# Spreading routing weights over the partitions by a broadcast transfer in place of selection matmuls, with the first routed expert two slots later and small operands padded

### Which function is being tuned?

```python
def _L0_ffn_ref(hidden_states, router_w, w_gate, w_up, w_down, ws_gate, ws_up, ws_down):
    TOP_K = 6
    B, S, D = hidden_states.shape                  # 128, 128, 256
    x = hidden_states.reshape(-1, D)
    scores = jax.nn.softmax(x @ router_w, axis=-1)             # 8 experts
    topk_w, topk_idx = jax.lax.top_k(scores, TOP_K)
    g = jnp.einsum('td,edf->etf', x, w_gate)
    u = jnp.einsum('td,edf->etf', x, w_up)
    f_all = jnp.einsum('etf,efd->ted', jax.nn.silu(g) * u, w_down)
    picked = jnp.take_along_axis(f_all, topk_idx[:, :, None], axis=1)
    y = jnp.sum(picked * topk_w[:, :, None], axis=1).reshape(B, S, D)
    return y + _glu_mlp(hidden_states, ws_gate, ws_up, ws_down)
h = embed(x)
h = h + attn(layernorm(h))
h = h + _L0_ffn_ref(layernorm(h), ...)
```

### What does the change do?

The three bf16 parts, the selection matrix and its matmuls are gone. VectorE writes the fp32 weights of both sequences into a [128, 128] tile whose other columns are zero, TensorE transposes it once, ScalarE copies 16 rows of 128 out of PSUM and stores them (8 KB) in a DRAM scratch row; in slot 10 ScalarE waits for that store and issues a transfer that reads the 8 KB once for each of the 128 partitions into `wbc` (1 MB). The factor 0.5 of the selection matrix moves into the softmax's product. `weigh` now waits for the whole `wbc` tile. Units 2 to 5 move from slots 8, 9, 10, 11 to 10, 11, 12, 12. The reciprocal sums, their transposes and the router logits are padded with zeros from 16 or 8 to 128 rows or columns.

```diff
-FIRST = {6: [0], 7: [1], 8: [2], 9: [3], 10: [4], 11: [5]}
+FIRST = {6: [0], 7: [1], 10: [2], 11: [3], 12: [4, 5]}
...
-        pick_r = sb("pick_r", [HEADS, KT, P], F32R)
-        sel_b = sb("sel_b", [PARTS * E, E, P], BF16)
+        pick_r = sb("pick_r", [P, KT, P], F32R)
...
-        sm, rsm = sb("sm", [P, GS, HEADS]), sb("rsm", [P, GS, HEADS])
+        sm, rsm = sb("sm", [P, GS, HEADS]), sb("rsm", [P, GS, P])
...
-        rT = pair("rT", [HEADS, GT])
+        rT = pair("rT", [P, GT])
...
-        wts, wr1 = (sb(n, [P, GS, E]) for n in ("wts", "wr1"))
-        wparts = sb("wparts", [P, GS, PARTS, E], BF16)
-        wT = sb("wT", [PARTS * E, GT], BF16)
+        wts = sb("wts", [P, P])
+        wT = sb("wT", [E * GS, SEQ])
+        w_rows = nc.dram_tensor("w_rows", (E * GT,), F32, kind="Internal").ap()
...
 def weigh(f, u):
-                pool.wait_ge(wbc_ready, at(f, E // 2, e // 2 + 1))
+                pool.wait_ge(wbc_ready, at(f, 16, 16))
...
 # ScalarE
                     if f is not None and t == 9:
                         act.wait_ge(w_posed, at(f, 1, 1))
-                        act.activation(wT[:], b_m[0:PARTS * E, 0:GT // 2].bitcast(BF16), ACT.Copy).then_inc(wT_ready, 1)
+                        if later(f):
+                            act.wait_ge(wbc_ready, at(f - 1, 16, 16))
+                        act.activation(wT[:], b_m[0:E * GS, 0:SEQ], ACT.Copy).then_inc(wT_ready, 1)
+                        act.wait_ge(wT_ready, at(f, 1, 1))
+                        act.dma_start(w_rows.rearrange("(r n) -> r n", n=SEQ), wT[:]).then_inc(w_out, 16)
...
-                    if f is not None and 9 <= t < 9 + E // 2:
-                        j = t - 9
-                        act.wait_ge(wbc_done, at(f, E // 2, j + 1))
+                    if f is not None and t == 10:
+                        act.wait_ge(w_out, at(f, 16, 16))
                         if later(f):
-                            act.wait_ge(hw_done, at(f - 1, E, 2 * j + 2))
-                        act.activation(wbc[:, 2 * j:2 * j + 2, :].rearrange("p e n -> p (e n)"), b_m[:],
-                                       ACT.Copy).then_inc(wbc_ready, 1)
+                            act.wait_ge(hw_done, at(f - 1, E, E))
+                        act.dma_start(wbc.rearrange("p e n -> p (e n)"), w_rows.partition_broadcast(P)).then_inc(wbc_ready, 16)
...
 # VectorE
-                dve.tensor_tensor(wts[:], p10[:, :, 0:E], left[:, :, 0:E], ALU.subtract).then_inc(route, 1)
-                dve.tensor_copy(wparts[:, :, 0, :], wts[:]).then_inc(route, 1)
-                dve.tensor_tensor(wr1[:], wts[:], wparts[:, :, 0, :], ALU.subtract).then_inc(route, 1)
-                dve.tensor_tensor(wparts[:, :, 1, :], wts[:], wparts[:, :, 0, :], ALU.subtract).then_inc(route, 1)
-                dve.tensor_tensor(wparts[:, :, 2, :], wr1[:], wparts[:, :, 1, :], ALU.subtract).then_inc(route, 1)
+                dve.tensor_tensor(wts[:, 0:E * GS].rearrange("p (e s) -> p s e", s=GS), p10[:, :, 0:E], left[:, :, 0:E],
+                                  ALU.subtract).then_inc(route, 1)
...
 # TensorE
                     if f is not None and t == 9:
                         pe.wait_ge(route, at(f, ROUTE, ROUTE))
-                        for s in range(GS):
-                            m = pe.transpose(b_m[0:PARTS * E, SEQ // 2 * s:SEQ // 2 * s + SEQ // 2].bitcast(BF16),
-                                             wparts[:, s].rearrange("p c e -> p (c e)"), ident_b[:])
-                        m.then_inc(w_posed, 1)
-                    if f is not None and 9 <= t < 9 + E // 2:
-                        j = t - 9
-                        if j == 0:
-                            pe.wait_ge(wT_ready, at(f, 1, 1))
-                        else:
-                            pe.wait_ge(wbc_ready, at(f, E // 2, j))
-                        for e2 in range(2):
-                            m = pe.matmul(b_m[:, GT * e2:GT * e2 + GT], sel_b[:, 2 * j + e2, :], wT[:],
-                                          start=True, stop=True)
-                        m.then_inc(wbc_done, 1)
+                        pe.transpose(b_m[:, 0:SEQ], wts[:], ident_f[:]).then_inc(w_posed, 1)
...
-                            m = pe.transpose(b_m[0:HEADS, SEQ * s:SEQ * s + SEQ], rsm[:, s, :], ident_f[:])
+                            m = pe.transpose(b_m[:, SEQ * s:SEQ * s + SEQ], rsm[:, s, :], ident_f[:])
...
-                            m = pe.transpose(b_m[:, GT + E * s:GT + E * s + E], lT[:, SEQ * s:SEQ * s + SEQ],
-                                             ident_f[0:E, 0:E])
+                            m = pe.transpose(b_m[:, GT + SEQ * s:GT + SEQ * s + SEQ], lT[:, SEQ * s:SEQ * s + SEQ],
+                                             ident_f[:])
```

More of the change, by code:

```diff
@@ L51 @@
 ATTN_EPS = 1e-9
-PARTS = 3
 LAG = 2
-FIRST = {6: [0], 7: [1], 8: [2], 9: [3], 10: [4], 11: [5]}
+FIRST = {6: [0], 7: [1], 10: [2], 11: [3], 12: [4, 5]}
 CARRY = {0: [6], 1: [7], 2: [8], 4: [9], 5: [10], 6: [11]}
@@ L74, in build @@
 def build(nc, ids, table, base_pe, gamma, beta, wq, bq, wk, bk, wv, bv, wo, bo,
-          router, gate, up, down, s_gate, s_up, s_down, ident, ident16, mask, pick, sel, out):
+          router, gate, up, down, s_gate, s_up, s_down, ident, ident16, mask, pick, out):
     n_rows = table.shape[0]
@@ L175, in build @@
         z2T = pair("z2T", [P, KT, GT])
-        lT_or_pick = sb("lT_or_pick", [HEADS, GT])
-        lT, pick_raw = lT_or_pick[0:E, :], lT_or_pick[:].rearrange("p (t n) -> p t n", t=KT)
+        lT_or_pick = sb("lT_or_pick", [P, GT])
+        lT, pick_raw = lT_or_pick[:], lT_or_pick[:].rearrange("p (t n) -> p t n", t=KT)
         lmax, esum, erec = sb("lmax", [P, GS]), sb("esum", [P, GS]), sb("erec", [P, GS])
@@ L225, in build @@
             "z2_posed", "z2T_ready", "l_done", "l_max", "r_exp", "route"))
-        w_posed, wT_ready, wbc_done, wbc_ready = (sem(n) for n in ("w_posed", "wT_ready", "wbc_done", "wbc_ready"))
+        w_posed, wT_ready, w_out, wbc_ready = (sem(n) for n in ("w_posed", "wT_ready", "w_out", "wbc_ready"))
         gu_done, tanh_done, a_done, b_done, hw_done, d_done, out_ready, out_sent = (sem(n) for n in (
             "gu_done", "tanh_done", "a_done", "b_done", "hw_done", "d_done", "out_ready", "out_sent"))
-        ROUTE = 12
+        ROUTE = 8
         KBD = 16 * HT
-        W_LOADS = 16 * 28
+        W_LOADS = 16 * 27
         def bodies(step, eng):
@@ L401, in _ @@
             pool.wait_ge(w_lo, 4)
-            pool.wait_ge(w_hi, 4)
-            pool.wait_ge(cleared, 1)
+            pool.wait_ge(w_hi, 5)
+            pool.memset(rsm[:], 0.0).then_inc(cleared, 1)
+            pool.memset(wts[:], 0.0).then_inc(cleared, 1)
+            pool.memset(lT, 0.0).then_inc(cleared, 1)
+            pool.wait_ge(cleared, 4)
             gather(0)
@@ L424, in _ @@
             load(pick_raw, pick)
-            load(sel_b[:], sel)
             load(ident_b[:], ident16)
@@ L478, in step @@
                         for s in range(GS):
-                            act.activation(ex[:, s, :], b_m[:, GT + E * s:GT + E * s + E], ACT.Exp,
+                            act.activation(ex[:, s, :], b_m[:, GT + SEQ * s:GT + SEQ * s + E], ACT.Exp,
                                            bias=lmax[:, s:s + 1], accum_out=esum[:, s:s + 1]).then_inc(r_exp, 1)
@@ L482, in step @@
                         act.wait_ge(r_posed, at(f, 1, 1))
-                        act.activation(rT[0][:], b_m[0:HEADS, 0:GT], ACT.Copy).then_inc(rT_hi, 1)
+                        act.activation(rT[0][:], b_m[:, 0:GT], ACT.Copy).then_inc(rT_hi, 1)
                     if f is not None and t == 5:
@@ L494, in step @@
                             act.wait_ge(l_raw, at(f, 1, 1))
-                            act.activation(lT, b_m[0:E, 0:GT], ACT.Copy).then_inc(lT_ready, 1)
+                            act.activation(lT[0:E, :], b_m[0:E, 0:GT], ACT.Copy).then_inc(lT_ready, 1)
                     if e is not None:
@@ L588, in _ @@
             dve.wait_ge(consts, 7)
-            dve.wait_ge(cleared, 1)
+            dve.wait_ge(cleared, 4)
             def quantise(g, part):
@@ L658, in route_softmax @@
                 dve.wait_ge(route, at(f, ROUTE, 1))
-                dve.tensor_tensor(p10[:, :, 0:E], ex[:], erec[:].unsqueeze(2).broadcast_to([P, GS, E]),
-                                  ALU.mult).then_inc(route, 1)
+                dve.scalar_tensor_tensor(p10[:, :, 0:E], ex[:], 0.5, erec[:].unsqueeze(2).broadcast_to([P, GS, E]),
+                                         ALU.mult, ALU.mult).then_inc(route, 1)
             def route_choose(f):
@@ L674, in route_choose @@
                 dve.wait_ge(route, at(f, ROUTE, 7))
-                dve.tensor_tensor(wts[:], p10[:, :, 0:E], left[:, :, 0:E], ALU.subtract).then_inc(route, 1)
-                dve.wait_ge(route, at(f, ROUTE, 8))
-                dve.tensor_copy(wparts[:, :, 0, :], wts[:]).then_inc(route, 1)
-                dve.wait_ge(route, at(f, ROUTE, 9))
```

(24 more changed lines are left out.)

### What did one profiled run look like?

One profiled execution on the slowest core, in us unless ns is written; L12 is line 12 of the kernel. 1 busy time (PEld: TensorE's weight loads), 2 busy tenths in 40 slices (PEclk: granted clock), 3 DMA queues, 4 the chain that ended last, 5 costly groups with the idle time before them and its releaser, 6 DMA issues.

```text
span 3355.2 us, 79312 instructions
## 1 busy us (share of the span) xinstructions
PE 3009.1 (90%) x25344; PEld 2639.2 (79%) x25344; DVE 2561.5 (76%) x5948; ACT 1789.3 (53%) x6982; POOL 1447.2 (43%) x1939
## 2 busy tenths in 40 slices
PE   0007999999999999999999999999999999999998
PEld 0005888888888888888888888888888888888887
DVE  8976777777777777777777777777777777777774
ACT  1004655555555555555555555555555565555653
POOL 3002544444444444444444444444444444444433
PEclk9998999999999999999999999999999999999999
DMA  8741111101110111011101110111011101110110
GB/s 296 240 153 22 23 27 24 27 18 26 24 27 20 24 23 27 21 24 24 27 21 24 24 27 21 24 24 27 20 24 25 26 20 24 24 27 21 24 20 10
DMA packets 115652, 130.11 MB, mean 39 GB/s; under 512 B 13404, under 2 KB 103660, under 8 KB 115204
## 3 DMA queue, kind: packets, MB, share of 16 engines
q1 hardware_dynamic: 99488, 101.84, 13.5%
q0 software_dynamic: 6144, 16.79, 1.7%
q10 hardware_dynamic: 9572, 5.91, 0.6%
HBM read 74.15 MB, written 16.78 MB: 27 GB/s over the span
## 4 chain that ended last, share of the span: by engine, by line
PE 88%; issue 2%; ACT 1%; DVE 1%; POOL 0%; SPq 0%; DMA 0%; POOLq 0%; DVEq 0%; ACTq 0%
PE b_g L848 11%; PE b_g L850 9%; PE b_g L849 9%; PE b_pt L881 7%; PE b_s L849 5%; PE b_s L850 5%; PE b_s L848 5%; PE b_y L848 5%; PE b_y L849 4%; PE b_y L850 4%; PE b_ct L896 4%; PE b_s L867 4%; PE b_m L1016 3%; PE b_m L848 2%; PE b_ct L997 1%
## 5 line engine op out<-in xcount | busy, mean ns | idle before, releaser
L452 ACT ACTIVATE early<-b_s,nm 128x128 f32<-128x128 f32 x2048 | 723.9, 366 | 357.4 <-DVE nm L643 347.3
L371 POOL TENSOR_TENSOR hh_lo<-late,hh_hi 128x256 fp32r<-128x256 f32 x640 | 472.5, 738 | 717.1 <-ACT hh_hi L465 711.0
L848 PE MATMUL b_g<-z2T_hi,gu_w_hi 128*128 128x256 f32 x2560 | 773.8, 302 | 0.0
L850 PE MATMUL b_g<-z2T_hi,gu_w_lo 128*128 128x256 f32 x2560 | 718.0, 280 | 0.0
L849 PE MATMUL b_g<-z2T_lo,gu_w_hi 128*128 128x256 f32 x2560 | 716.5, 280 | 0.0
L367 POOL TENSOR_TENSOR late<-late 128x256 f32<-128x256 f32 x512 | 391.6, 765 | 654.4 <-ACT late L532 332.4
L687 DVE SCALAR_TENSOR_TENSOR late<-late,b_g 128x256 f32<-128x256 f32 x640 | 268.6, 420 | 412.6 <-ACT late L540 410.5
L848 PEld LDWEIGHTS b_g<-z2T_hi,gu_w_hi 128*128 128x128 f32 x2560 | 486.7, 190 | 75.5 <-issue 58.4
L849 PEld LDWEIGHTS b_g<-z2T_lo,gu_w_hi 128*128 128x128 f32 x2560 | 485.5, 190 | 0.0
L850 PEld LDWEIGHTS b_g<-z2T_hi,gu_w_lo 128*128 128x128 f32 x2560 | 484.3, 189 | 0.0
L452 ACT ACTIVATION_READ_ACCUMULATOR early<-b_s,nm 128x1 f32 x2048 | 415.4, 203 | 0.0
(11 more groups left out here) (150 smaller groups left out, 7410.4 us busy)
## 6 DMA issues: line engine op xcount, KB each, us to landing
early<-in_table SPq DMA_DIRECT2D x58, 866.5 KB, 4.4
kbd<-early SPq DMA_DIRECT2D x512, 64.0 KB, 2.5
out<-late SPq DMA_DIRECT2D x64, 256.0 KB, 2.2
late<-in_table,gi POOLq DMA_INDIRECT x128, 2.8
late<-in_down ACTq DMA_DIRECT2D x1, 1024.0 KB
late<-in_gate ACTq DMA_DIRECT2D x2, 512.0 KB
late<-in_up ACTq DMA_DIRECT2D x2, 512.0 KB
late<-in_wq ACTq DMA_DIRECT2D x1, 256.0 KB
```

The lines of the kernel that those rows point to most:

```text
L371: pool.tensor_tensor(hh[1][:, u % HBUF, :], hw[:, u % 2, :], hh[0][:, u % HBUF, :].bitcast(F32), ALU.subtract).then_inc(h_lo, 1)
L452: act.activation(pr[:, q % PRS, j, :], b_s[q % 2][:, SEQ * j:SEQ * j + SEQ], ACT.Exp, bias=nm[:, q, j:j + 1], accum_out=sm[:, s, hd:hd + 1 ...
L848: pe.matmul(dst, lhs[0], rhs[0], start=start, stop=False, **kw)
L850: return pe.matmul(dst, lhs[1], rhs[0], start=False, stop=stop, **kw)
```

### How long did it take before?

| | |
|---|---|
| measured time, median of 3 | 3354.93 us (3353.4 to 3355.69) |
| the profiled execution, own time / span | 3356.98 us / 3355.2 us |
| mean granted TensorE clock | 0.992 of full speed |
| TensorE busy | 3009.1 us (90%) |
| VectorE busy | 2561.5 us (76%) |
| ScalarE busy | 1789.3 us (53%) |
| GpSimd busy | 1447.2 us (43%) |
| chain that ended last | TensorE 88%, issue 2%, ScalarE 1%, VectorE 1% |
| high part of a unit, ScalarE, L465, x640 | 422 ns each |
| low part of a unit, GpSimd, L371, x640 | 738 ns each |

### What was predicted before the run?

TensorE, 88% of the chain, was taken to bound the loop; -2.0 + 1.4 + 1.7 = +1.1 us a group over 64 groups, 70 us in all, shaded a little to 3412 us, range 3305 to 3505 us.

### Faster or slower?

Run time went up by 3.7%.

The changed kernel takes 3478.38 us (3474.84 to 3486.66) against 3355.1 us before: a ratio of 1.0372, 95% interval 1.0357 to 1.0387, so 123 us slower. The forecast had the direction and half the size (+57 us). The profiled execution spans 3479.4 us at a mean granted clock of 0.986 (before: 3355.2 us at 0.992).

A forecast was written before the change was run, and what follows sets the result against it.

The forecast's parts named there:

- The removed work: Slot 9's 1.06 us, three more selection pairs about 1.0 us, less one fp32 transpose perhaps 0.1 us: 2.0 us off a group.
- the freed 1.06 us of slot 9: TensorE, 1526.21 to 1527.27: two transposes, 0.46 us wait for ScalarE's copy and first selection pair, counted as removed.
- The wait in slot 8: Unit 2's 2.2 us of matmuls leave; projections need z's low part, ready at 1522.44: about 1.4 us a group becomes idle.
- The wait for the spread: TensorE reaches unit 2's down matmul near 1534.2, the low part ends near 1535.9: 1.7 us of waiting a group.
- The landing: Weights through DRAM: 8 KB store lands 2.2 us later at 1528.4, 1 MB spread at 1533.8, scaled from a 4.4 us load.
- The padding: Zero-padded transposes and matmuls taken as neutral, because a transpose steps by its moving columns.
- The other side: If the spread lands within about 4 us, the second wait nearly vanishes, kernel about 3310 us; faster given 0.32.

### Why the prediction had the direction and half the size

The forecast was 3412 us, 57 us more than before; measured were 3478.4 us, 123 us more.

**The main cause is the move of the units, not the transfer.** With constant weights and no transfer at all, the kernel takes 3201.3 us with units 2 to 5 in slots 8 to 11, and 3420.5 us with them in slots 10 to 12: 219 us for one line. With the selection matmuls kept, the same line costs 110 us (3356.9 to 3467.4 us). Either is more than the 58 us that waiting for the spread costs. TensorE runs its program in order, and the matmuls of units 2 and 3 had covered the turns through VectorE that slots 8 and 9 need. The account of the change, first with the removal before the move and then with the move before the removal and beside the forecast's terms (2.0, 1.4 and 1.7 us a group, times 64), with 3356.9 us for the kernel before as measured beside these runs:

| step | us |
|---|---|
| selection work out, operands padded, old slots (3356.9 to 3201.3) | -155.6 |
| units moved (3201.3 to 3420.5) | +219.3 |
| the multiplies wait for the spread's landing (3420.5 to 3478.4) | +57.8 |
| sum | +121.5 |

| step | forecast, us | measured, us |
|---|---|---|
| units moved, selection matmuls kept (3356.9 to 3467.4) | +90 | +110.5 |
| selection work out, operands padded, new slots (3467.4 to 3420.5) | -128 | -46.8 |
| the multiplies wait for the spread's landing (3420.5 to 3478.4) | +109 | +57.8 |
| sum | +70, given as +57 | +121.5 |

**The removed work: right in size, but not where it stands.** The forecast was 2.0 us a group, 128 us. In the old slots the removal, with the padding, gave 155.6 us, in a single run. In the new slots, where the forecast counted it, it gave only 47 us.

**The step that failed: one new wait was not seen.** The forecast counted the freed 1.06 us of slot 9 (the two transposes, the wait for ScalarE's copy and the first pair of selection matmuls) as a pure gain. But after the move the next matmuls of that slot, the products of the last probabilities, need a VectorE copy that ends about 1.2 us after the transpose of the weights starts. With the selection matmuls in place, they filled that gap; without them TensorE waits 1.0 us a group, 63 us in all, of the 81 us by which the removal fell short. In the same step the waits of down matmuls for GpSimd's low part grew from 2.9 to 16.1 us and the stops at the loop's turns from 32.9 to 37.8 us. The wait could have been read from the trace before, where the copy (VectorE) and its user (TensorE) are

```profile
1526.66 0.68 DVE L653 COPY early<-b_pt 128x512 f32<-128x512 f32 x1
...
1529.57 0.64 PE L896 MATMUL b_ct<-early 128*32 128x128 f32 x16
```

The copy ends 2.2 us before its user starts, and between them stand unit 3's matmuls (1527.27 to 1529.57 us): their 2.3 us were all of the slack.

**The wait in slot 8: right in size.** Forecast 1.4 us a group. Measured: 1.15 us for VectorE's seventh copy of transposed probabilities, which frees the bank for the eighth and last round of transposes, and then about 0.2 us, until the low part of z at 1517.87 us. The forecast named only the low part of z; the copy in front of it on VectorE comes first and makes most of the wait.

**The wait for the spread: too large.** Forecast 1.7 us a group, 109 us; measured 58 us. The landing was forecast well: 5.4 us for the spread in the forecast's times (4.4 us scaled by size gives 5.2 us) against a median of 5.9 us, and 2.2 us for the store against 1.4 us. What differs is when TensorE needs it. In the group of the changed kernel around 1521 us the low part of unit 2 is ready 10.0 us after the end of the weights' transpose (1521.10 to 1531.06 us; forecast 10.3 us), but TensorE takes 9.8 us to reach the down matmul that needs it, where the forecast had 8.6 us: the unseen wait in slot 9 lies between, and hides 1.0 us of the landing. So the three waits, 1.15, 1.0 and 0.9 us, come to what the forecast had for two, 3.1 us. That is luck, two errors that nearly cancel, and it does not make the sum right, since other time was left out.

**What was left out: the restarts of the loop and the clock.** At the loop's 13 turns TensorE stands still with no releaser shown, and this grew from 27.8 to 38.4 us. Behind many of these stops the granted clock is 0.50, the 1.2 GHz level. In one turn of the changed kernel, by windows (from:to, length, busy time and instructions of TensorE, its weight loads, VectorE, ScalarE, GpSimd, granted clock, DMA share, GB/s):

```profile
1537.80:1543.50 5.70, 5.60 (x23) 5.12 (x24) 2.04 (x5) 2.58 (x11) 0.73 (x1) 0.50 0.03 9
1543.50:1549.00 5.50, 5.50 (x41) 5.05 (x41) 3.01 (x7) 3.25 (x14) 1.71 (x3) 0.99 0.00 0
```

and in one of the kernel before:

```profile
1489.40:1492.20 2.80, 2.67 (x9) 2.02 (x10) 0.69 (x1) 0.32 (x1) 0.06 (x1) 0.50 0.04 12
1492.20:1497.00 4.80, 4.80 (x36) 4.18 (x35) 3.10 (x7) 3.14 (x17) 1.47 (x2) 1.00 0.00 0
```

In this pair of turns the slow stretch is twice as long after. Not every stop brings one: behind a stop of 2.26 us in the kernel before (window 1299 to 1304 us) and one of 2.78 us in the changed kernel (3132 to 3142 us) the clock is 1.00. The mean clock, 0.992 before and 0.986 after, puts about 54 us and 97 us at half speed (twice the missing share of the span). At half speed a matmul of 256 columns steps 0.21 us instead of 0.12 us, so the extra 43 us cost some 20 us; that is an estimate, and no run took the clock's share alone. The Trainium skill, "TensorE: Matmul & The Clock Gate", Part 1, has the clock as throttled by default and released by activity; this trace agrees, with 0.50 right behind a stop of 2.88 us. The short waits of slots 8 and 9 did not lower it: in the changed kernel it is 1.00 from 1515 to 1534 us, where one of each stands. What is left of the miss beyond these terms is not accounted for.

**The padding was not neutral.** The forecast took it as costing and giving nothing. The two rounds of matmuls that spread the reciprocal sums had 16 rows before; in the kernel before and in the changed one they read (start us, us, instruction):

```profile
1495.05 0.38 PE L960 MATMUL b_m<-rT_hi,pick_r 16*128 16x256 f32 x1
1495.27 0.28 PE L960 MATMUL b_m<-rT_lo,pick_r 16*128 16x256 f32 x1
...
1495.71 0.38 PE L848 MATMUL b_g<-z2T_hi,gu_w_hi 128*128 128x256 f32 x1
1495.93 0.28 PE L849 MATMUL b_g<-z2T_lo,gu_w_hi 128*128 128x256 f32 x1
```

```profile
1544.68 0.28 PE L956 MATMUL b_m<-rT_hi,pick_r 128*128 128x256 f32 x1
1544.80 0.28 PE L956 MATMUL b_m<-rT_lo,pick_r 128*128 128x256 f32 x1
...
1545.15 0.28 PE L844 MATMUL b_g<-z2T_hi,gu_w_hi 128*128 128x256 f32 x1
```

Going from 128 rows to 16 and back, the first matmul of each shape takes 0.22 us to the next instead of 0.12 us; with all 128 rows the pace is even. From the first of these matmuls to the first of the next unit it is 0.66 us before and 0.47 us after. The Trainium skill says in "TensorEngine Tiling (Array Packing)", Key Properties, that changing the tiling mode drains TensorE, and the extra 0.1 us at each change agrees with it; that 16 rows are another mode than 128 is taken for granted here, and no run shows it. The padding was not run alone, so what it gave of the 155.6 us and of the 47 us is not measured.

**The other side did not come about.** The forecast's way to a faster kernel was a spread that lands within 4 us. Even with no landing to wait for, the kernel took 3420 us, so with these slots no transfer could have made it faster.

### What carries over to other kernels?

On an engine that runs its program in order, work is also cover: before moving it, list for each place it leaves the operand that comes next, when that operand is ready, and how much of the slack the moved work itself was. And count a removal as a gain only after the move has been placed: here the same removal (with the padding) was worth 156 us in the old slots and 47 us in the new ones. A transfer that needs the schedule to make room for it has to be charged with that room, which cost 219 us once the selection matmuls were gone (110 us with them in place), against 58 us for waiting for the landing.

### What did the runs show of the hardware that was not expected?

- A spread of 8 KB from DRAM to 128 partitions (1 MB written) landed in 5.9 us while 512 KB of other copies were under way, and those took 4.9 us a copy instead of 2.5 us; the time did not change by it (3420.4 us with the spread running and not awaited, 3420.5 us without it). The Trainium skill, "SBUF — State Buffer", The DMA setup-cost knee, fits about 2 us plus the bytes over 436 GB/s, which would be an estimate of 4.4 us; the measured 5.9 us is longer.
- A store of 8 KB to DRAM landed in a median of 1.4 us, sooner than the 2.2 us of the 256 KB output store.
- The stop of TensorE at each of the loop's 13 turns, 1.7 to 3.0 us on average, is longer in the kernels that wait more elsewhere: 22.1 us in all with nearly no waits, 27.8 us before, 32.9 us with the units moved alone, 37.8 to 39.1 us with the units moved and the selection work gone. Why it grows was not tried.
